# A graph layer and its experts on one core: natural-row sums one turn behind their loads, x loaded first, first degrees before the last product with w, diagonal splits ahead of their z

**Trace summary.** The page is one execution under the profiler, slowest core; times in us unless marked ns, Lnnn a source line. Parts: engine busy times, 40 slices in busy tenths (PEclk is TensorE's granted clock), DMA queues, the critical chain, the costliest instruction groups (busy, mean ns, idle before and its releaser), DMA issues. The chain is left out here.

```text
span 825.8 us, 16204 instructions
## 1 busy us (share of the span) xinstructions
PE 718.9 (87%) x5436; PEld 682.2 (83%) x5437; DVE 515.1 (62%) x1045; ACT 391.3 (47%) x549; POOL 317.8 (38%) x418
## 2 busy tenths in 40 slices
PE   4879789999999999999999940189999999999980
PEld 4869789999999999999999940178888888888870
DVE  3666766687785856777765777045656656656650
ACT  3767664646455555675556363023333333433430
POOL 3000000000000001223487878247777777777740
PEclk9899999999999999999999955589999999999995
DMA  9986888776667677566899679324444444444436
GB/s 334 403 359 260 331 327 315 291 264 241 262 221 274 229 278 296 180 231 243 290 148 210 124 200 245 94 58 71 71 72 69 76 69 71 76 65 75 76 43 212
DMA packets 55991, 160.12 MB, mean 194 GB/s; under 512 B 7360, under 2 KB 37184, under 8 KB 43328
## 3 DMA queue, kind: packets, MB, share of 16 engines
q1 hardware_dynamic: 38896, 136.89, 48.9%
q0 software_dynamic: 15904, 19.35, 14.6%
q10 hardware_dynamic: 1136, 3.15, 1.2%
HBM read 141.20 MB, written 22.35 MB: 198 GB/s over the span
## 5 line engine op out<-in xcount | busy, mean ns | idle before, releaser
L1187 PE MATMUL ps_prod<-w1r,w2r 128*128 128x256 f32 x1664 | 309.1, 286 | 10.4 <-DVE w2r L917 6.6
L1187 PEld LDWEIGHTS ps_prod<-w1r,w2r 128*128 128x128 f32 x1664 | 264.4, 194 | 11.1 <-DVE w2r L917 7.1
L1187 PE MATMUL ps_prod<-w1l,w2r 128*128 128x256 f32 x832 | 237.1, 285 | 0.0
L917 DVE TENSOR_TENSOR w2r<-raw,w2r 128x2048 fp32r<-128x2048 f32 x55 | 126.0, 2292 | 79.4 <-ACT w2r L740 79.1
L740 ACT ACTIVATE w2r<-raw 128x2048 fp32r<-128x2048 f32 x55 | 105.2, 1912 | 123.8 <-PE ps_prod L1187 101.0
L1187 PEld LDWEIGHTS ps_prod<-w1l,w2r 128*128 128x128 f32 x832 | 161.4, 194 | 0.0
L1431 POOL DMA_INDIRECT sums<-yo,dst x71 | 112.8, 1588 | 45.2 <-ACT yo L1460 41.2
L696 POOL MEMSET eb<- 128x256 f32 x1 | 0.3, 317 | 298.2 <-DVE w1l L942 298.2
L1455 ACT ACTIVATE hr<-ps_ht 128x512 fp32r<-128x512 f32 x71 | 42.7, 602 | 117.4 <-PE ps_ht L1547 117.4
L672 POOL DMA_INDIRECT notes<-note,place x64 | 82.5, 1288 | 24.1 <-issue 18.9
L1539 PE MATMUL ps_o<-w2r,hr 128*128 x284 | 85.6, 302 | 3.6 <-issue 2.0
(11 more groups left out here) (183 smaller groups left out, 1310.6 us busy)
## 6 DMA issues: line engine op xcount, KB each, us to landing
raw<-adj_in SPq DMA_DIRECT2D x55, 1024.0 KB, 6.7
raw<-adj_rows_in SPq DMA_DIRECT2D x18, 1024.0 KB, 8.0
spare_l<-adj_rows_in SPq DMA_DIRECT2D x9, 1024.0 KB, 7.7
spare_r<-adj_rows_in SPq DMA_DIRECT2D x8, 1024.0 KB, 7.7
spare_r<-adj_in SPq DMA_DIRECT2D x5, 1024.0 KB, 6.6
ring_end<-w_in SPq DMA_DIRECT2D x9, 512.0 KB, 8.4
acc<-x_in SPq DMA_DIRECT2D x8, 512.0 KB, 12.3
spare_l<-adj_in SPq DMA_DIRECT2D x4, 1024.0 KB, 7.0
```

The lines of the kernel that those rows point to most:

```text
L917: dve.tensor_tensor(al[:, b.n % 2, :, :], ring(b.slot), ar[:, b.n % 2, :, :].bitcast(F32), ALU.subtract).then_inc(a_low, 1)
L1187: last = pe.matmul(halves[b.group.half][:, i, :], lhs, rhs, start=(b.first and sub == 0 and i % 2 == 0 and q == 0), stop=(b.closes and sub ...
```

**Timings so far.**

- median of 3 runs: 826.33 us (824.81 to 830.72)
- the profiled execution: its own time, its span: 827.79 us, 825.8 us
- busy: PE, PEld, DVE, ACT, POOL: 718.9, 682.2, 515.1, 391.3, 317.8 us
- ACT's half of a split, 128 x 2048 (L740): x55, 105.2 us, mean 1912 ns
- DVE's half of a split, 128 x 2048 (L917): x55, 126.0 us, mean 2292 ns

**Reference program.**

```python
# x [4096, 256], adj [4096, 4096] with a diagonal, w [256, 256]
def graph(x, adj, w):
    A = adj + eye(4096)
    d = rsqrt(sum(A, axis=1))                      # the degrees
    A_hat = A * d[:, None] * d[None, :]
    return elu((A_hat @ x) @ w)

x = x + graph(layernorm(x), adj, w)
x = x + top2_of_8_experts(layernorm(x), ...)       # not touched by the change
```

**Change tried.** The script of the work is reordered; no arithmetic changes. A piece now has two entries: "piece" is its load and "tally" its sum, one turn later in the eight turns. FIRST_LOADS names what is loaded in each turn, with block 0 near the end; w is loaded before x. The column sums of strip 0, the split of block 0, the degrees and z of strip 0 come before the last product with w, y(7), whose copy is made at product 2 ("last_y"), and whose moments at product 1. The column sums wait for seven copies of y, and y(7)'s bank is guarded by a wait in product. For the diagonal blocks of strips 1 to 7 the split is put ahead of their z. Column sums of strips 1 to 3 are put later, and so are some sums of blocks. GpSimd clears its tables once strip 4's z is there.

```diff
@@ -40,6 +40,11 @@
         [{0, 1, 2, 3, 4, 5, 6}, {7}], [{0, 1, 2, 3, 4, 5, 6, 7}]]
 PIECES_AT = [None, (1, 2, 2, 3, 3, 3), (4, 5, 6, 7, 7), (8, 9, 10, 11), (13, 14, 16, 18), (20, 21, 23, 24),
              (26, 28, 30, 32), (33, 34, 36, 37)]
+
+FIRST_LOADS = [[("x", 0), ("x", 1), ("piece", 0), ("x", 2)], [("piece", 1), ("x", 3)], [("piece", 2), ("x", 4)],
+               [("piece", 3), ("x", 5)], [("piece", 4), ("x", 6)], [("piece", 5), ("x", 7)], [("load", 0), ("piece", 6)],
+               [("piece", 7)]]
+FIRST_TALLIES = [[], [0], [1], [2], [3], [4], [5], [6], [7]]
 SPARE_UNTIL = (4, 4, 6, 6)
 TWO_HALVES = 42
 EPS = 1e-5
@@ -70,6 +75,8 @@
 STAGES = 6
 
 NOTES = 3
+
+CLEARED_BY = 5
 
 READY = 41
 
@@ -176,7 +183,7 @@
         for g in sorted(groups, key=lambda g: g.blocks[0].n):
             halves = range(2 if g.blocks[-1].n >= TWO_HALVES else 3)
             free = [k for k in halves if k not in taken or taken[k].blocks[-1].n < g.blocks[0].n]
-            free.sort(key=lambda k: taken[k].blocks[-1].n if k in taken else -1)
+            free.sort(key=lambda k: taken[k].blocks[-1].n if k in taken else -1 - k)
             g.half = free[0]
             g.before = taken.get(g.half)
             taken[g.half] = g
@@ -204,16 +211,17 @@
             if g is not self.ending[-1]:
                 (evicts[g.blocks[-1].n + 2] if g.blocks[-1].n + 2 <= end else late).append(("evict", g))
         loads = {n: [] for n in steps}
+        turns = {self.blocks[t, t].n: t for t in range(1, NB)}
         for b in self.mult:
             if b.i == b.j and b.sums and b.i:
                 ahead = b.n - 4
                 loads[max(ahead - 1, -1)].append(b)
-                inside[ahead].append(("sum", b))
+                inside[max(ahead, 2)].append(("sum", b))
                 continue
             if b.n:
                 loads[max(b.n - 2, -1)].append(b)
             if b.sums and b.n:
-                inside[b.n - 1].append(("sum", b))
+                inside[b.n if b.n - 1 in turns or b.n == 1 else b.n - 1].append(("sum", b))
         pieces = {n: [] for n in steps}
         for t in range(1, NB):
             for p, n in zip(self.pieces[t], PIECES_AT[t], strict=True):
@@ -221,9 +229,8 @@
         columns = {}
         for t in range(1, NB):
             d = self.blocks[t, t].n
-            columns[d - 3] = t
+            columns[d - (1 if t == 1 else 2 if t < 4 else 3)] = t
             inside[d - (1 if t < 4 else 2)].append(("degree", t))
-            inside[d - 1].append(("z", t))
         notes_at = {n: [] for n in range(end + 8)}
         for unit, e in zip(self.units, LEAVES):
             d = e + (unit in self.units[:-4])
@@ -244,28 +251,33 @@
             for kind, at in zip(("fetch", "high", "low"), steps_of, strict=True):
                 (notes_at if kind == "fetch" else inside)[at].append((kind, n))
 
-        first = list(self.pieces[0])
-        out = [("x", 0), ("first", 0), ("x", 1), ("load", self.mult[0])]
+        out = [("first", 0)]
         for t in range(NB):
-            if t + 2 < NB:
-                out.append(("x", t + 2))
-            out += [("turned_x", t), ("moments", t)]
+            for kind, k in FIRST_LOADS[t]:
+                out.append((kind, (k if kind == "x" else self.pieces[0][k] if kind == "piece" else self.mult[0])))
+            if t == NB - 1:
+                out.append(("sum", self.mult[0]))
+            out.append(("turned_x", t))
+            out += [("tally", self.pieces[0][k]) for k in FIRST_TALLIES[t]]
+            if t < NB - 1:
+                out.append(("moments", t))
             if t:
                 out.append(("y", t - 1))
-            for p in first[t * len(first) // NB:(t + 1) * len(first) // NB]:
-                out.append(("piece", p))
-            if t == 1:
-                out.append(("sum", self.mult[0]))
-            if t == 2:
-                out.append(("split", self.mult[0]))
-        out += [("y", NB - 1), ("columns", 0), ("degree", 0), ("z", 0)]
+        out += [("columns", 0), ("split", self.mult[0])]
+        out += [("tally", self.pieces[0][k]) for k in FIRST_TALLIES[NB]]
+        out += [("degree", 0), ("z", 0), ("y", NB - 1)]
         for n in steps:
             if n >= 0:
-                out += evicts[n]
-                out += [("split", self.mult[n])] * (n > 0)
-            out += [("piece", p) for p in pieces[n]]
+                opens = [("split", self.mult[n])] * (n > 0 and n not in turns)
+                out += opens + evicts[n] if n == 2 else evicts[n] + opens
+                out += [("last_y", NB - 1)] * (n == 2)
+            for p in pieces[n]:
+                out += [("piece", p), ("tally", p)]
             out += [("load", b) for b in loads[n]]
             out += inside[n]
+            out += [("moments", NB - 1)] * (n == 1)
+            if n + 1 in turns:
+                out += [("split", self.mult[n + 1]), ("z", turns[n + 1])]
             if n >= 0:
                 out += notes_at[n]
             if n in columns:
@@ -285,7 +297,7 @@
         self.columns_by = [0] * NB
         free_at = {}
         for at, (kind, what) in enumerate(self.script):
-            if kind == "piece":
+            if kind == "tally":
                 free_at[what] = at
                 n_run += len(what.runs)
                 what.n_run = n_run
@@ -692,7 +704,8 @@
             rows_gone(pool, n)
             pool.tensor_tensor(low, staged(n), high.bitcast(F32), ALU.subtract).then_inc(low_by_p, 1)
 
-        pool.wait_ge(z_low, NT)
+        pool.wait_ge(y_made, NB)
+        pool.wait_ge(z_low, CLEARED_BY * SUB)
         pool.memset(zeros, 0.0).then_inc(zeros_set, 1)
         pool.wait_ge(zeros_set, 1)
         pool.dma_start(sums[N:N + P, :], zeros).then_inc(cleared, 16)
@@ -812,9 +825,9 @@
         for kind, b in plan.script:
             if kind == "turned_x":
                 x_high_part(b)
-            if kind == "y":
+            if kind == "last_y" or kind == "y" and b < NB - 1:
                 y_copy(b)
-            if kind == "piece":
+            if kind == "tally":
                 sum_rows(b)
             if kind == "split":
                 a_high_part(b)
@@ -1173,7 +1186,7 @@
             pe.wait_ge(summed_v, plan.sums_by[t])
             if plan.columns_by[t] == 1:
                 pe.wait_ge(ones_set, 1)
-                pe.wait_ge(y_copied, NB)
+                pe.wait_ge(y_copied, NB - 1)
             for i in range(SUB):
                 for h in range(2):
                     last = pe.matmul(ps_deg[:, t * SUB + i:t * SUB + i + 1], sum_v[:, t % 3, h, i * P:(i + 1) * P],
@@ -1191,6 +1204,8 @@
 
         def product(b):
             pe.wait_ge(a_low, b.n + 1)
+            if b.first and not b.group.before and b.group.half == 0:
+                pe.wait_ge(y_copied, NB)
             if b.first and b.group.before:
                 pe.wait_ge(acc_added, b.group.before.n + 1)
             if b is end:
```

**Outcome.** Faster: a run takes 3.1% less time than it did.

| | before | after |
|---|---|---|
| median | 827.55 us (824.81 to 830.72, 4 runs) | 802.97 us (801.36 to 803.69, 4 runs) |
| ratio | | 0.9693, 95% interval 0.9671 to 0.9716 |
| the profiled execution: its time, its span | 827.79 us, 825.8 us | 802.86 us, 800.8 us |
| busy: PE, DVE, ACT | 718.9, 515.1, 391.3 us | 712.1, 513.3, 390.9 us |
| start of the first product | 60.66 us | 48.85 us |

What follows compares the result with a forecast made beforehand. In the first 61 us no engine is full; the chain of ACT, DVE and PE bounds, afterwards TensorE. From 826.3 us, 10 for the earlier start and 4 for the diagonal splits were taken: 812 us, range 805 to 821 us.

Steps and rivals of the forecast that it cites:

- ScalarE is held by loads in the turns: Eight turns of the start: without waits for fresh loads, the first product starts at 50 to 51 us, 10 us earlier.
- From the seventh copy to the first product: End of the start: 5.8 us before, now 8 to 9 us with the split of block 0 and one sum.
- The splits behind z: First two diagonals behind the start: split ahead of z saves 3 us each, 6 us, less about 2 us.
- The later sums and moments: Between the products: later sums and the last moments now fall there and cost about 2 us.
- An earlier start is carried to the end: After the start: TensorE is busy 68.7 of 70 us at full clock, so the 10 us gained stay.
- The other side: Early diagonals: late slots delay loads, VectorE is late for splits; 5 us at each of three, 830 us.

**Why the prediction was right in its direction and too small.**

The main cause of the 24.6 us (827.55 to 802.97 us) is the start, all that comes ahead of the products of A and y: the first of these products started 11.8 us earlier (48.85 against 60.66 us), and by the split of the next block, block 1, the lead was 14.1 us of an end lead of 24.8. The larger part of the start is the eight turns, in which x is transposed, split and multiplied with w and natural rows are summed. With these turns alone put back as before, the kernel took 813.93 us, 12.8 us of the gain by its ratio (0.9848 against 0.9693), with some 5 us to either side. The other parts, each put back alone: the diagonal splits behind their z 5.5 us, the last product with w ahead of the first degrees 4.1 us, the places of the sums of blocks and of the column sums 3.1 us. The four add up to 25.5 us, where the whole is 25.4 us by its ratio; with such an interval on the first, that they meet is luck. In the one trace of each, VectorE's half of the split of block 50 of the 64 ended later than in the changed kernel by 7.0, 6.9, 4.8 and 1.9 us, 20.6 of 24.8 us, and there the turns are worth no more than the diagonal splits.

- *ScalarE is held by loads in the turns; freed of them it takes turns of 4.1 us from about 12 us on, the seventh copy of y ends at about 41 us, and the first product starts at 50 to 51 us.* The times held: 41.0 us and 48.85 us, an earlier start by 11.8 us where 10 were forecast. The working had two misses that cancel. A turn took 3.74 us, and the first copy of y ended only at 18.6 us, where a first turn of 4.1 us would have put it at 16.1 us: ScalarE stood 2.82 us for the first product with w, which ran at half clock. The reason given, the loads, was part of it. With each natural row sum put back into the turn of its own load, the kernel took 805.16 us (2.0 us) and the first product started 2.2 us later, for which one wait of ScalarE for a load, 2.43 us, is enough. With the old order of loads put back the first product was where it was (48.76 us), though ScalarE stood 3.96 us for the first of the rows: what the chain needed stood ahead of that wait. With both put back the kernel took 809.24 us (8.2 us) and the first product started 4.0 us later. A further part is the split of block 0, which the prediction counted only where it had gone to and not where it had been taken from: put among the turns again, on top of the old order of loads, it raised the time from 805.55 to 811.45 us, and the first product started at 52.33 us.
- *From the seventh copy to the first product 8 to 9 us.* It was 7.85 us.
- *The splits behind z: 3 us at each of two diagonals, 6 us, less 2 us for the later sums and moments.* This is the step that failed. Between the first product and the sixteenth the changed kernel gained another 13 us and not 4. The waits were read rightly: 5.12 us before the first product of strip 1 became 1.66 us, 3.5 us less, and 3.42 us at the next diagonal became 0.82 us, 2.6 us less. Missing was the slow clock that came with them. After standing 5.12 us TensorE took that product at half clock, with 0.58 us for its first matmul against 0.36 us in the changed kernel, and with the splits put back the mean granted clock from 70 to 90 us was 0.83 instead of 1.00. Behind the 3.42 us the clock fell a microsecond into the product and stayed at half from 124.18 to 127.33 us; the changed kernel had the full clock there. Each diagonal gave 4.9 us: at the first 3.5 us of wait and 1.4 us beside it, at the second 2.6 us and 2.3 us. The half clock, 3.5 us long at the first and 3.2 us at the second, makes up most or all of what came beside the waits.
- *The later sums and moments cost 2 us.* The new places of sums and column sums gave 3.1 us instead; the moments were not put back alone.
- *The clock at the first product* was not in the sum at all. Before, TensorE stood 3.75 us ahead of it and then had a mean clock of 0.71 over 10 us, and the lead grew from 11.8 us there to 14.1 us at block 1, 2.3 us. With the last product with w put back ahead of the degrees the first product was only 2.2 us later, yet block 2 was 4.3 us late, at a mean clock of 0.80 from 48 to 70 us instead of 1.00. The changed kernel does that last product in the stretch in which the clock falls, beside VectorE's degrees.
- *An earlier start is carried to the end.* It was: the lead is 24.8 us at block 15 and 24.8 us at block 62.
- *The other side, slots freed late by the later sums,* did not come: the DMA engines' share from 60 to 70 us rose from 0.13 to 1.03, with the first product, which frees a slot, 11.8 us earlier.

The Trainium skill says in TensorE: Matmul & The Clock Gate, Part 1, that the engine's default state is the throttled one and activity releases it. The rows agree in the main: every stretch of half clock in the graph layer comes behind a stand or soon behind one. But the length of the stand does not settle it. Leaving out the first 17 us of the execution, half clock from the first matmul on came behind stands of 3.75, 3.77, 4.00, 4.90, 5.12 and 5.80 us, and in single traces behind 2.82 and 1.94 us and, following 16 matmuls of one column, behind 0.82 us. Behind stands of 2.84, 3.07, 3.42, 3.58 and 3.70 us the clock fell some 0.6 to 1.5 us into the work, and behind one of 3.71 us not at all.

What stays open: the kernels with old turns spread widely, the one with all of the turns put back from 807.36 to 816.34 us. Its three slower executions have a lower mean clock (0.938 and 0.935 against 0.947), but with the old order of loads and block 0 split among the turns 805.22 us came at a mean of 0.943 and 811.50 us at 0.944, so the clock doesn't account for all of it. Only the fastest execution of each of the two has a trace, and where the others lost their time isn't shown. Why the clock fell behind some stands and not behind others of the same length isn't shown either.

**What to carry to other kernels.**

Where an engine works through one script in order, look not only at the wait itself but at which short entry stands behind a long or a late one. Here a wait of 3.96 us for a load cost nothing once the entry that the chain needed stood ahead of it, and a split of 1.9 us put into the chain, with the sum of that block, made the first product start 3.6 us later. When a stand of TensorE goes, look at the clock behind it too; here 1.4 to 2.3 us went beside the wait itself at each of three stands. Where a stand can't be avoided, work that nobody waits for can take the slow clock. In seven of the eight kernels with the last product with w behind the first degrees that product took all or nearly all of it; in the eighth the half clock fell on the first product of A and y.

**What the runs showed of the hardware.**

- In all ten traces TensorE ran at half clock for some microseconds between the first column sums and the second product of A and y. The column sums are 16 matmuls of one column each (1.92 us before the change) behind a stand of 1.26 to 3.48 us. In the kernel of before and with the last product with w put back this was the first product, behind another 3.75 and 5.80 us; in the changed kernel it began 0.9 us behind the sums, at 43.98 us, within the last product with w (0.41 us for a matmul instead of 0.28 us). The same 16 matmuls in the middle of the products (1.84 us, at 66.20 us in the changed kernel), with no stand beside them, left the clock full.
- At the second diagonal, 16 matmuls of one column and then a stand of 0.81 to 0.83 us occur in seven of the traces. In four of them the clock fell to half there, in three, the changed kernel among them, it stayed full.
- The fourth product with w came behind 3.70 us of idle time in the kernel of before and 3.71 us in the one with the old turns put back, with the same order of work: 0.83 mean clock from 30 to 40 us in the first, 1.00 in the second.
- One and the same kernel can differ by more than 1% between executions: with the old turns put back 807.36 us at a mean clock of 0.947 and 816.34 us at 0.935; with the old order of loads and block 0 split among the turns 805.22 us and 811.50 us at 0.943 and 0.944. The changed kernel, with few stands, spread over 801.36 to 803.69 us.
